# Three attention stages: PSUM banks shared in turn, one folding on GpSimd left out, engines' orders rearranged

**Profile.** The page is one execution under the profiler, slowest core; times in us unless marked ns, Lnnn a source line. Parts: engine busy times, 40 slices in busy tenths (PEclk is TensorE's granted clock), DMA queues, the critical chain, the costliest instruction groups (busy, mean ns, idle before and its releaser), DMA issues. The chain is left out here.

```text
span 2933.9 us, 40400 instructions
## 1 busy us (share of the span) xinstructions
PE 2215.1 (75%) x12940; PEld 1477.4 (50%) x12941; DVE 1259.9 (43%) x3708; ACT 1066.5 (36%) x2773; POOL 1005.0 (34%) x1008
## 2 busy tenths in 40 slices
PE   3878876993599857788699977878621788858797
PEld 2656653551255535555466645555311466547554
DVE  3666656662011155565322265655456010055543
ACT  1556661110133235556412155656300222134332
POOL 3666753333011135455300034444300233217400
PEclk9999988996799979899899999999655899975699
DMA  6000000001511120000300000000030333233101
GB/s 169 8 16 9 9 12 14 0 0 52 218 39 40 32 72 15 9 15 1 74 0 0 8 15 9 16 8 2 1 116 1 130 87 89 54 116 103 45 0 57
DMA packets 82768, 122.04 MB, mean 42 GB/s; under 512 B 12044, under 2 KB 66095, under 8 KB 79024
## 3 DMA queue, kind: packets, MB, share of 16 engines
q1 hardware_dynamic: 72768, 103.06, 11.0%
q0 software_dynamic: 9552, 16.95, 2.5%
q10 hardware_dynamic: 288, 0.00, 0.0%
HBM read 89.42 MB, written 31.48 MB: 41 GB/s over the span
## 5 line engine op out<-in xcount | busy, mean ns | idle before, releaser
L708 ACT ACTIVATE a_p<-a_s_ps,a_negm 128x128 f32<-128x128 f32 x1536 | 433.3, 423 | 287.4 <-DVE a_negm L507 175.8
L409 POOL TENSOR_TENSOR a_fold<-a_p 128x512 f32<-128x512 f32 x192 | 242.8, 1269 | 270.1 <-ACT a_p L708 270.1
L882 PE MATMUL a_pT_ps<-c_ident,a_p 128*128 128x128 f32 x1536 | 248.1, 298 | 5.6 <-ACT a_p L708 3.8
L882 PEld LDWEIGHTS a_pT_ps<-c_ident,a_p 128*128 128x128 f32 x1536 | 206.7, 156 | 60.7 <-issue 44.4
L162 PE MATMUL f_h_ps<-f_xT,f_w 128*128 128x512 f32 x512 | 227.0, 602 | 9.2 <-ACT f_xT L132 4.7
L661 ACT ACTIVATE a_pT<-a_pT_ps 128x512 f32<-128x512 f32 x288 | 180.7, 629 | 89.6 <-PE a_pT_ps L882 88.3
L904 PE MATMUL a_oy_ps<-c_ident,a_wide 128*128 128x128 f32 x192 | 45.4, 323 | 190.2 <-ACT a_o_sb L661 144.5
L507 DVE TENSOR_REDUCE a_negm<-a_s_ps 128x4 f32<-128x512 f32 x256 | 160.3, 668 | 49.8 <-PE a_s_ps L872 49.8
L139 ACT ACTIVATE f_h<-f_h_ps,f_b 128x512 f32<-128x512 f32 (+1 forms) x128 | 88.0, 688 | 257.1 <-PE f_h_ps L162 257.1
L162 PEld LDWEIGHTS f_h_ps<-f_xT,f_w 128*128 128x128 f32 x512 | 98.3, 194 | 128.0 <-issue 127.5
L775 PE MATMUL a_oy_ps<-in_sb_wo,a_oT 128*128 128x256 f32 x384 | 136.2, 488 | 11.5 <-DVE a_oT L539 2.2
(11 more groups left out here) (377 smaller groups left out, 4586.5 us busy)
## 6 DMA issues: line engine op xcount, KB each, us to landing
ce_w<-in_f_w SPq DMA_DIRECT2D x16, 1024.0 KB, 7.9
in_sb_cT<-in_ctxT SPq DMA_DIRECT2D x16, 512.0 KB, 4.0
ga_nm<-neg_max_dram SPq DMA_DIRECT2D x64, 128.0 KB, 3.1
slot_rows<-pad SPq DMA_DIRECT2D x13, 387.0 KB, 10.8
ro_xs<-slot_rows SPq DMA_DIRECT2D x39, 129.0 KB, 2.1
rows_dram<-rows SPq DMA_DIRECT2D x4, 1056.0 KB, 12.0
x_sb<-in_x SPq DMA_DIRECT2D x4, 1024.0 KB, 10.4
ro_wg<-in_f_gate SPq DMA_DIRECT2D x1, 4096.0 KB, 13.2
```

The costliest lines, as they stand in the source:

```text
L409: G_.tensor_tensor(fold1[:, two, :, :], p[:, u % 2, two, :, 0:S // 2], p[:, u % 2, two, :, S // 2:S], ALU.add).then_inc(s["fold1"], 1)
L708: e = nc.scalar.activation(p[:, u % 2, i, a, :], s_ps[:, i, a, :], ACT.Exp, scale=(1.0 if rel is None else -1.0), bias=negm[:, u % 2, i, a ...
L882: last = nc.tensor.transpose(pT_ps[:, i % 2, a, :], p[:, u % 2, i, a, :], ident[:, :])
```

**Old kernel.**

| | us |
|---|---|
| median of three runs | 2941.74 (2939.66 to 2942.15) |
| profiled execution | 2936.1 |
| its span | 2933.9 |
| busy: PE, weight loads, VectorE, ScalarE, GpSimd | 2215.1, 1477.4, 1259.9, 1066.5, 1005.0 |

**Task.**

```python
x = x + tanh(g_xattn[0]) * L0_xattn(_layernorm(x), ctx_1024, ctx_1024, ...)   # with biases and rotation
x = x + tanh(g_ffn[0]) * L0_ffn(...)
x = x + tanh(g_xattn[1]) * L1_xattn(ctx_1024, ctx_1024, _layernorm(x), ...)   # with biases
x = x + tanh(g_ffn[1]) * L1_ffn(...)
x = x + tanh(g_xattn[2]) * L2_xattn(_layernorm(x), ctx_1024, ctx_1024, mask, ..., rel_emb)
...
# one attention:
q, k, v = proj(x, Wq), proj(ctx, Wk), proj(ctx, Wv)          # (32, 16 heads, 128, 16)
attn = softmax(einsum('bhqd,bhkd->bhqk', q, k) * scale)      # 128 x 128 per head
out = einsum('bhqk,bhkd->bhqd', attn, v).reshape(32, 128, 256) @ Wo + bo
```

**Patch.**

- The two banks `pT_ps` and the one bank `a_ps` become three banks `w_ps`, taken in turn by units and by the turned probabilities; before each use TensorE waits for the read-out of the use three places earlier. Four semaphores `pT0` to `pT3` stand for the read-outs.
- `fold3` is gone: VectorE sums 32 columns a head.
- `dve_turns`: in layers 0 and 1 VectorE copies out turns 0 and 1, ScalarE 2 and 3 (before: layer 0, turn 0 on VectorE; layer 1, turns 0 and 2).
- ScalarE copies out both halves of the turned input (`x0` as well as `x1`).
- The orders of all engines in a step change: in layers 1 and 2 `sums` comes after the second `shift` and `reciprocals` after the third; TensorE's `rec_turn` and `out_project` come later.
- At the start, the last three quarters of `x` and the filling of `slot_rows` are issued from the first attention, between its loads of context, instead of ahead of it.

```diff
         fold2 = sb("fold2", [P, 4, 4, S // 4])
-        fold3 = sb("fold3", [P, 4, 4, S // 8])
-        pT_ps = ps("pT_ps", [P, 2, 4, P])
         oy_ps = ps("oy_ps", [P, 512])
-        a_ps = ps("a_ps", [P, 512])
+        w_ps = ps("w_ps", [P, 3, 512])
...
-            plan = ((("x0", 0), ("k0", 0)), (("x1", 0), ("k1", 0)), ...
+            plan = ((("k0", 0), ("x0", 0)), (("k1", 0), ("x1", 0)), ...
+        def banked(u):
+            units = units_at(u)
+            turns = [(u, i) for i in range(4)]
+            return (first if u == 0 else []) + units[0:1] + turns[0:2] + units[1:2] + turns[2:3] + units[2:3] + turns[3:4]
         def bank_of(i):
-            return 4 if i >= len(order0) else i % 5
+            return i % 7 if i < len(order0) else 4 + i % 3
...
-            return rel is None and (i == 0 or (i == 2 and not rope))
+            return rel is None and i < 2
...
                 G_.tensor_tensor(fold2[...], fold1[:, :, :, 0:S // 4], fold1[:, :, :, S // 4:S // 2], ALU.add)
-                G_.tensor_tensor(fold3[...], fold2[:, :, :, 0:S // 8], fold2[:, :, :, S // 8:S // 4], ALU.add)
...
             def sums(u):
                 V.tensor_reduce(ssum[...],
-                                fold3[...].rearrange("p i (j e) s -> p i j e s", j=KD), AX.X, ALU.add)
+                                fold2[...].rearrange("p i (j e) s -> p i j e s", j=KD), AX.X, ALU.add)
...
 VectorE's order of a step
-                if 0 <= u - 1 < B and not rope:
-                    sums(u - 1)
-                    reciprocals(u - 1)
                 if live:
                     shift(u, 0)
                     shift(u, 1)
-                if 0 <= u - 1 < B and rope:
+                if behind and not rope:
                     sums(u - 1)
                 if live:
                     shift(u, 2)
-                if 0 <= u - 1 < B and rope:
+                if behind and not rope:
                     reciprocals(u - 1)
...
                 if live and dve_turns(0):
                     pT_out(u, 0)
+                    pT_out(u, 1)
+                if behind and rope:
+                    sums(u - 1)
+                    reciprocals(u - 1)
...
+                    means(t)
+                if behind:
+                    residual(u - 1)
...
 TensorE's order of a step
                 for ch, n in units[0:1]:
                     unit(ch, n)
-                if 0 <= u - 1 < B:
-                    rec_turn(u - 1)
                 if live:
                     p_turn(u, 0)
-                if 0 <= u - 1 < B:
-                    out_project(u - 1)
-                if live:
                     p_turn(u, 1)
                 for ch, n in units[1:2]:
                     unit(ch, n)
+                if behind and not rope:
+                    rec_turn(u - 1)
                 if live:
                     p_turn(u, 2)
                 for ch, n in units[2:3]:
                     unit(ch, n)
+                if behind and rope:
+                    rec_turn(u - 1)
+                if behind and not rope:
+                    out_project(u - 1)
                 if live:
                     p_turn(u, 3)
+                if behind and rope:
+                    out_project(u - 1)
```

More of the change, by code:

```diff
@@ L335, in units_at, with bank @@
             return [(ch + d, n) for n, d in plan[u % CT] if ch + d < NCH]
-        sequence = [(0, n) for n in order0] + first + [v for u in range(B) for v in units_at(u)]
-        place = {v: i + 1 for i, v in enumerate(sequence)}
+        def banked(u):
+            units = units_at(u)
+            turns = [(u, i) for i in range(4)]
+            return (first if u == 0 else []) + units[0:1] + turns[0:2] + units[1:2] + turns[2:3] + units[2:3] + turns[3:4]
+        sequence = [(0, n) for n in order0] + [v for u in range(B) for v in banked(u)]
+        place = {v: i for i, v in enumerate(sequence)}
+        unit_place = {v: i + 1 for i, v in enumerate(v for v in sequence if isinstance(v[1], str))}
         def number(ch, n):
[L341 to L346, removed]
+            return unit_place[(ch, n)]
         def bank_of(i):
-            return 4 if i >= len(order0) else i % 5
+            return i % 7 if i < len(order0) else 4 + i % 3
+        def bank(a, b):
+            k = bank_of(place[(a, b)])
+            return s_ps[:, k, :, :].rearrange("p a s -> p (a s)") if k < 4 else w_ps[:, k - 4, :]
         ahead = 2 if rope else 0
@@ L375, in _ @@
             load_ctx(1)
+            if beside:
+                beside(sp, 0)
             for ch in range(2, NCH):
@@ L378, in _ @@
                 load_ctx(ch)
+                if beside:
+                    beside(sp, ch - 1)
         @block.gpsimd
@@ L413, in quarter @@
                 if u:
-                    pool.wait_ge(s["fold3"], u)
+                    pool.wait_ge(s["ssum"], u)
                 G_.tensor_tensor(fold2[:, :, :, :], fold1[:, :, :, 0:S // 4], fold1[:, :, :, S // 4:S // 2], ALU.add).then_inc(s["fold2"], 1)
[L416 to L419, removed]
             def widen(u):
@@ L437, in _ @@
                     add_bias_row(u + CT)
-                if 0 <= u - 1 < B:
+                if 0 <= u - 1 < B and not rope:
                     widen(u - 1)
-                if rstd_at(u) is not None:
-                    rstd_of(rstd_at(u))
                 if 0 <= u < B:
                     halve(u, 0)
+                if 0 <= u - 1 < B and rope:
+                    widen(u - 1)
+                if 0 <= u < B:
                     halve(u, 1)
@@ L450, in _ @@
                         rotate(CT * ch + int(n[1]))
+                if rstd_at(u) is not None:
+                    rstd_of(rstd_at(u))
         @block.vector
@@ L515, in sums @@
             def sums(u):
-                dve.wait_ge(s["fold3"], u + 1)
+                dve.wait_ge(s["fold2"], u + 1)
                 if u:
@@ L519, in sums @@
                 V.tensor_reduce(ssum[:, :].rearrange("p (j i e) -> p i j e", j=KD, e=2),
-                                fold3[:, :, :, :].rearrange("p i (j e) s -> p i j e s", j=KD), AX.X, ALU.add).then_inc(s["ssum"], 1)
+                                fold2[:, :, :, :].rearrange("p i (j e) s -> p i j e s", j=KD), AX.X, ALU.add).then_inc(s["ssum"], 1)
             def reciprocals(u):
@@ L611, in _ @@
                 live = 0 <= u < B
-                if 0 <= u - 1 < B and not rope:
-                    sums(u - 1)
-                    reciprocals(u - 1)
+                behind = 0 <= u - 1 < B
                 if live:
@@ L621, in _ @@
                     shift(u, 2)
-                if 0 <= u - 1 < B and rope:
+                if behind and not rope:
                     reciprocals(u - 1)
-                if 0 <= u - 1 < B and rel is not None:
-                    oT_out(u - 1)
                 if live:
                     shift(u, 3)
-                if 0 <= u - 1 < B and rel is None:
-                    oT_out(u - 1)
                 if u == 0:
@@ L632, in _ @@
                         work(ch, n)
-                for ch, n in units[0:1]:
-                    work(ch, n)
+                if rope:
+                    for ch, n in units[0:1]:
+                        work(ch, n)
                 if live and dve_turns(0):
                     pT_out(u, 0)
-                if 0 <= u - 1 < B:
-                    residual(u - 1)
+                    pT_out(u, 1)
+                if behind and rope:
+                    sums(u - 1)
+                    reciprocals(u - 1)
+                if not rope:
+                    for ch, n in units[0:1]:
+                        work(ch, n)
+                    if behind:
+                        oT_out(u - 1)
                 for ch, n in units[1:2]:
[L640 to L643, removed]
+                    work(ch, n)
                 for t in norms_at(u):
                     norm(t)
+                if behind and rope:
+                    oT_out(u - 1)
                 for t in stats_at(u):
@@ L649, in _ @@
                     stats(t)
[L650 to L653, removed]
                     means(t)
-                for ch, n in units[2:3]:
-                    work(ch, n)
+                if behind:
+                    residual(u - 1)
         @block.scalar
@@ L682, in v_out, with x_out @@
                 copy(out, bank(ch, f"v{two}").rearrange("p (h f d) -> p h f d", f=2, d=HD)).then_inc(s["v_act"], 1)
-            def x_out(ch):
-                act.wait_ge(s["unit"], number(ch, "x1"))
-                copy(xT[:, ch % 2, 1, :], bank(ch, "x1")).then_inc(s["x_act"], 1)
+            def x_out(ch, j):
+                act.wait_ge(s["unit"], number(ch, f"x{j}"))
+                copy(xT[:, ch % 2, j, :], bank(ch, f"x{j}")).then_inc(s["x_act"], 1)
             def turned(t):
@@ L724, in work @@
                     v_out(ch, int(n[1]))
-                elif n == "x1":
-                    x_out(ch)
+                elif n[0] == "x":
+                    x_out(ch, int(n[1]))
                 elif n[0] == "t":
```

(66 more changed lines are left out.)

29 lines of the change are left out of this document (10 added, 19 removed).

**Outcome.** The edit saved 3.5% of the run time.

The kernel after takes 2835.7 us (median of four, 2831.2 to 2850.1) against 2941.9 us: 0.9649 of the time before (95% interval 0.9613 to 0.9685), 106 us faster. The profiled execution took 2832.75 us, its span is 2830.9.

The account below looks back on a forecast made before the run. The prediction took the attentions as bound by a loop through four engines; gains of 1.3, 1.0 and 0.6 us a step in layers 1, 0 and 2 made 32 x 2.9 = 93 us off 2941.74, about 2850 us, range 2785 to 2925.

Parts of the forecast that it names:

- A mean wait: Layer 2: VectorE waits for GpSimd's last folding 56.7 us in 19 steps, 3.0 us a step, ahead of the first maximum.
- What made the maxima late: Layer 1: scores end at 1211.00, VectorE starts the maxima only at 1212.76, since it has the sums to do first.
- The start: Start of the kernel: said only that it may add a few us, outside the 93 us counted.
- Layer 1: Attention steps of layer 1: a gain of 1.3 us a step, 40% of the 3.26 us a tighter order could give back.
- The idle gap of 2.39 us: Layer 1, TensorE before the turned reciprocals: with 0.87 us of slower projection behind it, up to 3.26 us a step.
- Layer 0: Attention steps of layer 0: a gain of 1.0 us a step; VectorE's folding wait there was 1.2 us a step.
- Layer 2: Attention steps of layer 2: a gain of 0.6 us a step, where the sum now stands between the maxima.
- The third folding: VectorE's sums, now over 512 elements: each should cost about 0.6 us instead of 0.42, adding work to VectorE.

**Why the prediction was right in the total, and wrong in what it was made of.**

The forecast was 2850 us (2785 to 2925), faster with 0.82; the time is 2835.7 us, 106 us less than before where 93 were forecast. The 93 were to come from the engines' new orders and the shared banks in the three layers. Put on top of the rest of the change, these gave 15 us (2850.4 to 2835.7 us). The other 91 came from a move that the forecast did not see (62) and from the start, which it said "may add a few" (29). So the total is near by luck: misses in both directions cancelled.

**The main cause, which the forecast did not see.** Of the 106 us, 62 come with one move: GpSimd's two small operations for the next chunk's normalisation go from the head of its step to the end. The kernel before with this move alone took 2879.5 us instead of 2941. Before, GpSimd waited in every fourth step for VectorE's means, 145.9 us in 20 waits, with its foldings queued behind; VectorE, which has the sums ahead of the maxima in layers 1 and 2, then waited for the foldings and started the maxima late. These steps mostly took 15 to 16 us, the others 10 to 13. With the move GpSimd's waits for the means fell to 35.9 us, and VectorE's for the last folding from 180.5 to 132.6. The forecast named one half of this stall, VectorE's order, and passed over the other, though the move is in the full diff. The Trainium skill, page "PSUM — Partial Sum Buffer", section "Engine vs sequencer instructions", says that the queues of ScalarE, VectorE and GpSimd are strictly first in, first out. This case's trace agrees: the foldings, whose data lay ready, started only behind the two operations, after a wait of 8.51 us.

**A mean wait was read as a wait of every step.** The forecast took 56.7 us in 19 steps of layer 2 as 3.0 us a step. In the timeline the waits of four steps are 6.0, 1.5, 3.6 us and none; the mean hides that they differ, and with it the long step. The list of waits with counts and longest ones points to it: GpSimd's 145.9 us are 20 waits of up to 10.0 us, about one in four steps.

**What made the maxima late was read in part.** In the step of layer 1 that the forecast read, the scores end at 1211.00 us and the maxima start at 1212.76, "since it has the sums to do first". VectorE's timeline there shows that sums and reciprocals fill 0.6 of the 1.76 us; the rest is the next chunk's normalisation and statistics:

```profile
1210.11 1.58 DVE L470 TENSOR_SCALAR a_xn<-x_sb,a_mv,a_rstd 128x256 f32<-128x256 f32 x2
...
1212.15 0.41 DVE L519 TENSOR_REDUCE a_ssum<-a_fold 128x16 f32<-128x256 f32 x1
1212.59 0.25 DVE L526 RECIPROCAL a_rec<-a_ssum 128x16 f32<-128x16 f32 x1
```

**The start was mis-sized.** Issuing the last loads of `x` and the filling of a buffer from the first attention was, in the forecast, a thing that "may add a few". It is worth 29 us (2879.5 to 2850.4 us, put on top of the move alone): the first scores come at 31 us instead of 57, because SyncE needed until 34 us to issue the loads and the 13 transfers of the filling, and all engines waited for its block to end.

**Layer 1: right mechanism, with a smaller share than forecast.** Maxima ahead of the sums and a later reciprocals' turn were to shorten its steps by 1.3 us; they went from 11.54 to 9.83 us in the mean, 53 us in the layer. But the move alone gives 21 of these. The rest of the change gives the other 32, most of it without the banks: with the banks used as before the layer took 308.1 us (304.6 after, 337.4 with move and start only), which is 0.95 us a step. The new orders were not taken apart from the copies that VectorE and ScalarE exchanged, nor from the folding left out. The idle gap of 2.39 us on TensorE ahead of the reciprocals' turn went, and the projection behind it takes 1.13 us instead of 2.00. Before, the granted clock was 1.00 from 1200 to 1212 us and 0.51, about half of full speed, from 1215 to 1218, right behind that gap; in the layer's stretch it is 0.98 after and 0.90 before. The Trainium skill, page "TensorE: Matmul & The Clock Gate", section "What's actually happening", states two levels, 1.2 and 2.4 GHz, the lower when the engine has been idle. The trace agrees as far as it shows it: the projection took 1.77 times as long behind the gap, and the mean granted clock was lower in the stretch that had the gaps.

**Layer 0: right size, wrong reason.** 1.0 us a step was forecast, without a working, and 0.92 measured (11.29 to 10.37), but the move alone brought the whole of it (322.4 us against 321.4 after). The rest of the change sums to nothing there: with the banks used as before, the layer takes 13.8 us longer, so the other parts cost it about what the banks in turn give back. Some 7 us of that cost go with the folding left out (314.3 us with it put back). The Trainium skill, page "Perfetto Trace Analysis", section "Matmuls", says to rotate independent groups of matmuls through different PSUM banks so that the read-out of one overlaps the next. Layer 0, with three units a step, agrees (without it TensorE's weight loads waited 1.3 us for a read-out in nearly every step, of which 0.44 came through). In layers 1 and 2 the difference is 3.5 and 3.2 us, too small to read: layer 1 took 307.2 us against 304.6 in a run that changed no line of it.

**Layer 2: wrong sign.** A gain of 0.6 us a step was forecast; its steps went from 11.84 to 11.94 us. The move gives 15 us there, and the rest of the change takes 18 back. It goes with the new orders: the kernel after with this layer's old order took 2810.8 us, 25 us less than the kernel after, and the layer 344.2 us instead of 370.2. In the new order the reciprocals' turn and the output projection moved from a place where TensorE waits for exponentials to the stretch between the last exponentials and the next scores, which grew from 3.11 us with the old order to 5.10 in the mean. The granted clock in the layer is 0.93 in the new order and 0.99 in the old; what the clock and what the places cost was not taken apart.

**The third folding was no term.** A sum over 32 columns takes 0.68 us, near the 0.6 forecast, against 0.42. But with GpSimd's third folding back the time is 2835.2 us, the same: the 7 us that the layer with rotation would save by it do not show in the total.

In sum, step by step onto the kernel before: the move 62 us, the start 29 us, and the banks and orders 15 us, of which layer 1 gained 33 and layer 2 lost 19. The parts depend on the order in which they are added. With the two operations put back in the kernel after (in layer 0 only ahead of the second folding) it took 2856.2 us in one run, so there the move is worth only 20 us. That kernel has the start, the orders and the banks and is 86 us faster than before; less 29 for the start, orders and banks are worth some 57 us without the move (an estimate), against 15 with it and the 93 forecast. The likely reason is that maxima ahead of the sums hide most of the same stall: in that run VectorE waited only 12.0 us for the foldings. The new orders without the banks and without the move were not run.

**What to carry to other kernels.**

On an engine that takes its work in order, put an operation that waits for the end of another engine's step behind the work whose data is ready, however small it is: two operations of 1.2 us together cost 62 us here. Read a wait with its count and its longest one before dividing its total by the steps, and look at four steps in a row where work comes once in four. Place work of an in-order engine where that engine waits anyway, layer by layer: in the layer that lost 19 us, putting the old order back made the kernel 25 us faster still, while in another the change with the same order gained 33.

**What the runs showed of the hardware that was not expected.**

The issue of a transfer can itself take long: 13 transfers of 387 KB took SyncE 19.88 us behind three loads of x, 1.5 us each, while three of the same issued later took 2.08 us, 0.7 each. Whether what was queued ahead or the number in a row makes the difference, no run shows. GpSimd's power over 128x4 elements takes 1.02 us, nearly as long as its sum of 128x512 elements (1.27 us).
